# A two-layer GraphSAGE kernel: where the column of runs that cross partitions is worked on

## The chip, the cores and the metric

The kernel runs on one core of a Trainium2 chip. The metric is the device time of one execution in microseconds (us), as a median over runs. The engines are TensorE (PE; PEld is its weight load), VectorE (DVE), ScalarE (ACT), GpSimd (POOL) and SyncE (SP), which here only issues DMAs. Each engine takes its instructions in order from a queue of its own; they meet through semaphores.

## The reference

There are 100,000 nodes of 256 features in float32 and 125,000 edges: 12,500 random ones in both directions and a self loop for each node, sorted by destination.

```python
def _sage_conv(x, src, dst, Wl, bl, Wr, num_nodes):
    agg = segment_sum(x[src], dst)            # sum over the edges of a node
    cnt = segment_sum(ones, dst)
    mean = agg / maximum(cnt, 1.0)[:, None]
    out = mean @ Wl.T + bl + x @ Wr.T
    return out / maximum(norm(out), EPS)
h = relu(_sage_conv(x, src, dst, W1l, b1l, W1r, n))
h = _sage_conv(h, src, dst, W2l, b2l, W2r, n)
return layernorm(x + h)
```

## The kernel before

A node whose only edge is its self loop has itself as the mean, so both layers are one product each with the sum of the two weight matrices. The *sweep* (`dense_and_first`) does this for all nodes, 512 to a tile, three tiles (slots) to an iteration and six steps (two blocks of 128 nodes) in each. There are TRI = 65 whole iterations and a tail, `step(TRI, 0)`. It writes h to `h_all` and the finished rows to `out`.

The other nodes are found by `prepare_edges`. Each partition holds a run of 977 edges in order. The edges that matter are walked through in *columns*: a column holds one edge of each partition, a block has CB = 8 columns, and the inputs here give nb = 28 blocks. DVE keeps a running sum `acc` over a partition's edges, which starts again where the destination changes (`column_sum`, or `pair_sums` in the second layer). A column is then worked on in stages: `mean` on ACT (L472), `transposes` on PE into `ps_colT` (L480), `copy_transposed` on ACT to `colT` (L490), `products` on PE (L496), `norms` on ACT (L509), `inverse_norms` on DVE (L520), and the output, which in the first layer is ReLU on ACT (`finish`, L893) and a store on SP (`store_columns`, L700). These stages stand in the six steps of a sweep iteration, by the tables SUM, TURN, MULTIPLY and FINISH.

A node whose edges begin in one partition and end in a later one is in none of those columns. Its parts are put together in one more column, after the last block, that is, number `nb`: the sums of the ends are kept in `over_sum`; PE multiplies the 0/1 matrix `carry` with the last `acc`, to move a partition's open sum to the partition in which its run ends (L1145); DVE adds the two and the node's own row (`over_total`, L1151); then follow the same stages as above, for one column. Both layers do this. It needs the running sums of all blocks.

The order is written out by hand. `loops` (L614) lists the sweep for PE, ACT and DVE: iterations with the passes that sort the edges (np = 10 here), one in between, the first with columns, a loop of those (n1 = 28 in all), one that ends the last block, and then plain iterations up to TRI. Then come the tail and a `finale` that drains the residual and the layer norm of the last steps. Blocks that find no room beside the sweep (nb > n1) follow in a loop under an `If` (`alone`); here there are none, and the `If` is passed over. `counts` reads nb, n1 and np from `nb_i`, which L349 to L357 compute. Behind `loops` each engine has its part of the extra column: `over_column` on PE (L858), L963 to L967 on ACT, L1137 and L1138 on DVE, and on SP the store at L749, behind the last stores of h and out.

The block then ends, some semaphores are cleared, and the second layer runs (`second_layer`, L1162): for each pair of columns SP loads h of the node itself and x, POOL gathers h of the source, and DVE, ACT and PE work on four pairs at different stages (`stage`, L1201); POOL scatters the result into `out`. Behind its loop the engines finish the last block, a pair at a time. After this comes the extra column: L1328 on PE, L1375 to L1379 on ACT, L1469 to L1474 on DVE, and POOL scatters it at L1303.

Of the kernel before, what the change touches and what calls it, by code (L numbers as in the profile page):

```python
# [8 lines left out]
ALU = mybir.AluOpType  # L9
# [41 lines left out]
RECORDS, LATER_ROWS = 0, 3  # L51
HB = CB // 2
# [79 lines left out]
def prepare_edges(nc, first, v):  # L132
# [63 lines left out]
    with nc.Block() as block:  # L196
# [87 lines left out]
        def _(dve):  # L284
# [67 lines left out]
            then(ve.tensor_scalar(nbi[:], v["nb_i"][:, 4:5], -1.0, float(TRI - 3), ALU.mult, ALU.add))  # L352
# [202 lines left out]
def dense_and_first(nc, stack, v, b):  # L555
# [51 lines left out]

    def counts(eng):
        nb = eng.value_load(v["nb_i"][0:1, 0:1], min_val=1, max_val=MAXB)
        n1 = eng.value_load(v["nb_i"][0:1, 5:6], min_val=0, max_val=TRI - 5) + 1  # L610
        np = eng.value_load(v["nb_i"][0:1, 6:7], min_val=0, max_val=-(-MAXB // PASSES) - 1) + 1
        return nb, n1, np

    def loops(eng, step, finale=None, passes=None, between=None, block_end=None, alone=None):  # L614
# [30 lines left out]
        with eng.Fori(np + 2 + n1, TRI) as i:  # L645
            for k in range(PAIRS):
                step(i, k)
        step(TRI, 0)
        if finale:
            finale()  # L650
        if alone:
            with eng.If(nb > n1):
                with eng.Fori(n1, nb) as i:
                    alone(i)
                    if block_end:
                        for k in range(PAIRS):
                            block_end(k, i, nb)
        return nb
# [18 lines left out]
    with nc.Block() as block:  # L677
        @block.sync
        def _(sp):
# [20 lines left out]
            def store_columns(i, j, columns=2):  # L700

                for n in range(columns):
                    q = CB - 1 - j - n
                    rows = P * CB * i + P * (1 + q) if columns == 2 else 0
                    sp.wait_ge(s["drained"], CB * i + CB - 1 - q + 3)
                    sp.dma_start(h_all[bass.ds(HID0 + rows, P), :], b["col_out"][:, q, :]).then_inc(s["stored"][q], 16)

# [9 lines left out]
            def with_columns(i, now, before):  # L717
                for t in range(SLOTS):
                    whole_slot(i, t)
                    for k in (2 * t, 2 * t + 1):  # L720
                        for block, j in beside(FINISH, k, now, before):
                            store_columns(block, j)
# [22 lines left out]
            with sp.If(nb > n1):  # L745
                with sp.Fori(n1, nb) as i:
                    for j in range(0, CB, 2):
                        store_columns(i, j)
            store_columns(nb, 0, 1)  # L749
# [55 lines left out]
        def _(pe):  # L805
# [25 lines left out]
            def step(i, k, now=None, before=None, early=False):  # L831
# [9 lines left out]
                for block, j in beside(TURN, k, now, before):  # L841
                    col["transposes"](pe, block, j)
                    col["transposes"](pe, block, j + 1)
                pe.wait_ge(h_made, u + 1)
# [12 lines left out]
            nb = loops(pe, step, lambda: layer_2(TRI, 1, 0), alone=alone)  # L857
            over_column(pe, nb, s, b, v, nc, col)  # L858

        @block.scalar  # L860
        def _(act):
# [55 lines left out]
            def step(i, k, now=None, before=None, early=False):  # L917
# [15 lines left out]
                for block, j in beside(TURN, k, now, before):  # L933
                    col["mean"](act, block, j)
                    col["mean"](act, block, j + 1)
                    store_own(block, j)
                if k < PAIRS - 1 and not is_tail(i):
                    squares_1(i, k + 1)
                elif k == PAIRS - 1:
                    squares_1(i + 1, 0)  # L940
                delayed(act, i, k, 1, early, lambda: squares_2(i, k, (k + 1) % 2))
                for block, j in beside(MULTIPLY, k, now, before):
                    col["norms"](act, block, j)

            def alone(i):
                for pair in range(0, CB, 2):
# [5 lines left out]
                    finish(i, pair)  # L952

# [9 lines left out]
            col["mean"](act, nb, 0)  # L963
            col["copy_transposed"](act, nb, 0)
            store_own(nb, 0, 1)
            col["norms"](act, nb, 0, 1)
            finish(nb, 0, 1)  # L967
# [4 lines left out]
        def _(dve):  # L972
# [102 lines left out]
            def step(i, k, now=None, before=None, early=False):  # L1075
                u = PAIRS * i + k
                for block, j in beside(FINISH, k, now, before):
                    col["inverse_norms"](dve, block, j)
                delayed(dve, i, k, 2, early, lambda: residual(i, k, k % 2))
                delayed(dve, i, k, 3, early, lambda: normalise(i, k, (k + 1) % 2))  # L1080
                if not is_tail(i):
                    norm_1(u + 1)
                for block, columns in beside(SUM, k, now, None):
# [51 lines left out]
            nb = loops(dve, step, finale, passes, between, block_end, alone)  # L1135

            over_total(dve, nb, s, b, v, nc, col)  # L1137
            col["inverse_norms"](dve, nb, 0)  # L1138


def over_column(pe, nb, s, b, v, nc, col):

    pe.wait_ge(s["acc_made"], CB * nb)
    pe.wait_ge(s["copied"], CB * nb)
    nc.tensor.matmul(b["ps_colT"][1][:].rearrange("p h c -> p (h c)")[:, 0:D + 1], v["carry"][:], b["acc"][1][:],  # L1145
                     start=True, stop=True).then_inc(s["carried"], 1)
    col["transposes"](pe, nb, 0)
    col["products"](pe, nb, 0)
# [13 lines left out]
def second_layer(nc, stack, v, b):  # L1162
# [54 lines left out]
    with nc.Block() as block:  # L1217
# [91 lines left out]
        def _(pe):  # L1309
# [16 lines left out]
            stage(last + 1, 0, 2, pair_of("products"))  # L1326
            stage(last + 1, 1, 2, pair_of("products"))
            over_column(pe, last + 1, s, b, v, nc, col)  # L1328

        @block.scalar  # L1330
        def _(act):
# [36 lines left out]
            for pair in range(4):  # L1368
                if pair < 2:
                    stage(last + 1, pair, 2, pair_of("copy_transposed"))  # L1370
                if pair < 3:
# [3 lines left out]
            col["mean"](act, last + 1, 0)  # L1375
            col["copy_transposed"](act, last + 1, 0)
# [5 lines left out]
        def _(dve):  # L1382
# [86 lines left out]
            over_total(dve, last + 1, s, b, v, nc, col)  # L1469
# [29 lines left out]
```

## Time and profile before

| | us |
|---|---|
| Time, median of three runs (2980.2 to 2986.87) | 2981.43 |
| Time of the profiled execution | 2984.32 |
| Its span in the profile | 2982.2 |

In the span PE is busy for 2774.8 us, DVE for 2337.7, ACT for 2175.8 and POOL for 1598.5. The sweep's last row is at 2346.30, the second layer's first at 2351.11 (rows 5 below). A row of a timeline gives the start and the length of an instruction (or of several merged ones, x2), its engine and line, what it writes and reads, and, in brackets, how long the engine had been idle and what released it. SPq and ACTq rows are issues of DMAs, not their transfer. L12 is line 12 of the kernel before.

### The profile page before, as it was taken

The page shows a single profiled execution, that of the slowest core. Times are in us where ns is not written, and L with a number is a line of the kernel's source. Part 1 is how long each engine was busy: PE and PEld are TensorE (multiplying, and loading weights), DVE is VectorE, ACT ScalarE, POOL GpSimd, SP SyncE. Part 2 cuts the span into 40 slices and gives each one's busy share as a digit, 9 for nine tenths or more (in the row PEclk, how much of TensorE's full clock was granted, in tenths as well). Part 3 has the DMA queues.
Part 4 walks back from the last instruction along what each step waited for, and adds up shares of the span by engine and source line. Part 5 has one row for each costly group of instructions (what it writes and reads, how often), then busy time and mean ns, then how long its engine had stood idle before and what let it go on. Part 6 is the DMA issues. An engine that isn't in the chain of part 4 may idle for free. (4 is left out here: it accounts for less than half of the span.)

```text
span 2982.2 us, 66333 instructions
## 1 busy us (share of the span) xinstructions
PE 2774.8 (93%) x14458; PEld 2335.7 (78%) x14458; DVE 2337.7 (78%) x9172; ACT 2175.8 (73%) x8065; POOL 1598.5 (54%) x1654
## 2 busy tenths in 40 slices
PE   0999989999999999999999999999999698888886
PEld 0777768888888888888888888888888577777775
DVE  5799967777777777777777777777777699899986
ACT  0676757777777778777777777777777477777775
POOL 1000067777777777777766554543000277777775
PEclk9999999999999999999999999999999799999998
DMA  3566666777777777777777677767777456666663
GB/s 134 201 225 215 216 206 216 240 239 243 234 248 236 239 236 236 236 236 241 239 239 225 239 243 242 247 238 243 248 237 244 144 160 183 189 191 189 190 190 119
DMA packets 309503, 649.79 MB, mean 218 GB/s; under 512 B 63915, under 2 KB 180491, under 8 KB 308824
## 3 DMA queue, kind: packets, MB, share of 16 engines
q1 hardware_dynamic: 211056, 506.86, 49.1%
q0 software_dynamic: 64896, 111.94, 14.6%
q10 hardware_dynamic: 33512, 30.57, 3.0%
q8 instruction: 12, 0.20, 0.0%
q14 instruction: 27, 0.22, 0.0%
HBM read 354.98 MB, written 300.99 MB: 220 GB/s over the span
## 5 line engine op out<-in xcount | busy, mean ns | idle before, releaser
L763 POOL DMA_INDIRECT got<-edge_records,e_idx x232 | 232.1, 1000 | 398.5 <-DVE e_idx L993 328.3
L1258 POOL DMA_INDIRECT gathered<-h_all,get_idx x224 | 225.3, 1006 | 361.4 <-DVE get_idx L1427 292.7
L821 PE MATMUL ps_z1a<-w1s_sb,xT_tile 128*128 128x256 f32 x1568 | 371.8, 380 | 0.0
L821 PE MATMUL ps_z2a<-w2s_sb,hT 128*128 128x256 f32 x1568 | 370.4, 379 | 0.0
L821 PE MATMUL ps_z2b<-w2s_sb,hT 128*128 128x256 f32 x1560 | 369.6, 380 | 0.0
L821 PE MATMUL ps_z1b<-w1s_sb,xT_tile 128*128 128x256 f32 x1560 | 369.4, 380 | 0.0
L821 PEld LDWEIGHTS ps_z2a<-w2s_sb,hT 128*128 128x128 f32 x1568 | 298.2, 190 | 55.3
L821 PEld LDWEIGHTS ps_z2b<-w2s_sb,hT 128*128 128x128 f32 x1560 | 297.6, 191 | 55.3
L514 ACT ACTIVATE col_junk<-ps_col 128x256 bf16<-128x256 f32 x450 | 168.5, 380 | 233.0 <-PE ps_col L505 228.7
L821 PEld LDWEIGHTS ps_z1a<-w1s_sb,xT_tile 128*128 128x128 f32 x1568 | 299.1, 191 | 38.1
L821 PEld LDWEIGHTS ps_z1b<-w1s_sb,xT_tile 128*128 128x128 f32 x1560 | 297.1, 190 | 37.9
L1051 DVE BATCH_NORM_STATS2 stats<-o_tile 128x6 f32<-128x256 f32 x782 | 294.4, 418 | 13.4
L1066 DVE TENSOR_SCALAR o_tile<-o_tile,mv,rstd 128x256 f32<-128x256 f32 x782 | 291.9, 415 | 14.4
L776 POOL DMA_INDIRECT gathered<-x,src_i x224 | 217.0, 969 | 129.4 <-PE ps_colT L487 64.5
L1264 POOL DMA_INDIRECT out<-col_out,put_idx x224 | 237.9, 1062 | 82.5 <-issue 62.7
L485 PE MATMUL ps_colT<-ident,mean 128*128 128x128 f32 x900 | 180.0, 282 | 99.6 <-ACT mean L477 99.6
L780 POOL DMA_INDIRECT redirect<-slot_i,put_i x224 | 231.3, 1033 | 68.3 <-issue 66.8
L797 POOL DMA_INDIRECT r_got<-redirect,r_idx x224 | 214.2, 956 | 88.7 <-issue 66.2
L778 POOL DMA_INDIRECT own<-x,dst_i x224 | 216.8, 968 | 69.4 <-issue 68.5
L407 DVE RECIPROCAL q<-rt 128x2 f32<-128x2 f32 x782 | 124.7, 160 | 158.2 <-ACT rt L878 107.9
L847 PE MATMUL ps_hT<-ident,h_tile 128*128 128x128 f32 x1564 | 237.6, 275 | 7.4 <-ACT h_tile L924 6.4
L427 DVE SCALAR_TENSOR_TENSOR acc<-acc,cur,gathered 128x257 f32<-128x257 f32 x448 | 215.2, 480 | 35.2 <-DMA gathered<-h_all,get_idx 23.0
(176 smaller groups left out, 7028.9 us busy)
## 6 DMA issues: line engine op xcount, KB each, us to landing
xT_tile<-xT SPq DMA_DIRECT2D x195, 512.0 KB, 5.0
x_tile<-x SPq DMA_DIRECT2D x195, 512.0 KB
h_all<-h_tile SPq DMA_DIRECT2D x195, 512.0 KB
out<-o_tile SPq DMA_DIRECT2D x195, 512.0 KB, 3.0
self_x<-own ACTq DMA_DIRECT2D x225, 128.0 KB
h_all<-col_out SPq DMA_DIRECT2D x225, 128.0 KB
own<-h_all SPq DMA_DIRECT2D x225, 128.0 KB
x_own<-self_x SPq DMA_DIRECT2D x225, 128.0 KB
```

Of the source, the lines that this page charges most:

```text
L427: ve.scalar_tensor_tensor(b["acc"][par][:], b["acc"][1 - par][:], cur[:, 2, q:q + 1], b["gathered"][:, q, :], ALU.mult, ALU.add).then_inc( ...
L763: nc.gpsimd.indirect_dma_start(got[:, q, :], None, v["recs"], bass.IndirectOffsetOnAxis(v["e_idx"][:, q:q + 1], 0)).then_inc(rec_got, 16)
L776: nc.gpsimd.indirect_dma_start(b["gathered"][:, q, 0:D], None, x, bass.IndirectOffsetOnAxis(v["src_i"][:, q:q + 1], 0)).then_inc(s["gather ...
L778: nc.gpsimd.indirect_dma_start(b["own"][:, q, 0:D], None, x, bass.IndirectOffsetOnAxis(v["dst_i"][:, q:q + 1], 0)).then_inc(s["own"][q], 16)
L780: nc.gpsimd.indirect_dma_start(v["redirect"], bass.IndirectOffsetOnAxis(v["put_i"][:, q:q + 1], 0), v["slot_i"][:, q:q + 1], None, bounds_ ...
L797: nc.gpsimd.indirect_dma_start(r_got[:, q:q + 1], None, v["redirect"], bass.IndirectOffsetOnAxis(r_idx[:, q:q + 1], 0)).then_inc(r_found, 16)
L821: last = te.matmul(z[:, r, :], aT[:, r, h, :], w[:, h, :], start=False, stop=(r == 1 and h == H - 1))
L847: last = te.transpose(ps_hT[:, r, h * P:(h + 1) * P], ht[k // 2][:, 2 * (k % 2) + r, h * P:(h + 1) * P], ident[:])
L1051: last = ve.bn_stats(stats[:, r, :], ot[t][:, j + r, :])
L1066: last = ve.tensor_scalar(ot[t][:, j + r, :], ot[t][:, j + r, :], mv[:, par, r, 0:1], rstd[:, r:r + 1], ALU.subtract, ALU.mult)
L1258: nc.gpsimd.indirect_dma_start(b["gathered"][:, q, 0:D], None, table, bass.IndirectOffsetOnAxis(get_idx[j // HB][:, q % HB:q % HB + 1], 0) ...
L1264: nc.gpsimd.indirect_dma_start(out, bass.IndirectOffsetOnAxis(put_idx[j // HB][:, q % HB:q % HB + 1], 0), b["col_out"][:, q, :], None, bou ...
```

## The change

In the first layer the extra column's stages leave the places behind `loops` and stand in the six steps of the last whole iteration, TRI - 1, which is written out behind the loop (`total` is nb there, else None): the carry product in step 0 (PE), `over_total` in step 1 (DVE), mean and the store of the own row in step 2 (ACT), transposes in step 3 (PE), copy (ACT), products (PE) and norms (ACT) in step 4, inverse norm (DVE) and ReLU (ACT) in step 5. SP's store keeps its place behind the last stores. The leftover blocks under their `If` move in front of that iteration, their stores go from SP to ACT, and n1 is at most one less.

In the second layer the carry product stands behind the products of the last block's pair 4, `over_total` behind DVE's output of pair 2, mean behind ACT's copies of pair 6, and the copy in front of the norms of pair 6.

```diff
@@ -49,6 +49,7 @@
 RECORDS, LATER_ROWS = 0, 3
+CARRY = 0
 HB = CB // 2
@@ -349,7 +350,7 @@
             then(ve.tensor_scalar(v["nb_i"][:, 6:7], v["nb_i"][:, 4:5], -1.0, None, ALU.add))
-            then(ve.tensor_scalar(nbi[:], v["nb_i"][:, 4:5], -1.0, float(TRI - 3), ALU.mult, ALU.add))
+            then(ve.tensor_scalar(nbi[:], v["nb_i"][:, 4:5], -1.0, float(TRI - 4), ALU.mult, ALU.add))
             then(ve.tensor_tensor(v["nb_i"][:, 1:2], nbi[:], v["nb_i"][:, 0:1], ALU.min))
@@ -605,9 +606,17 @@
+    def store_columns(eng, i, j, columns=2):
...
+        for n in range(columns):
+            q = CB - 1 - j - n
+            rows = P * CB * i + P * (1 + q) if columns == 2 else 0
+            eng.wait_ge(s["drained"], CB * i + CB - 1 - q + 3)
+            eng.dma_start(h_all[bass.ds(HID0 + rows, P), :], b["col_out"][:, q, :]).then_inc(s["stored"][q], 16)
...
         nb = eng.value_load(v["nb_i"][0:1, 0:1], min_val=1, max_val=MAXB)
-        n1 = eng.value_load(v["nb_i"][0:1, 5:6], min_val=0, max_val=TRI - 5) + 1
+        n1 = eng.value_load(v["nb_i"][0:1, 5:6], min_val=0, max_val=TRI - 6) + 1
         np = eng.value_load(v["nb_i"][0:1, 6:7], min_val=0, max_val=-(-MAXB // PASSES) - 1) + 1
@@ -642,12 +651,9 @@
         with_columns(np + 1 + n1, None, n1 - 1)
-        with eng.Fori(np + 2 + n1, TRI) as i:
+        with eng.Fori(np + 2 + n1, TRI - 1) as i:
             for k in range(PAIRS):
                 step(i, k)
-        step(TRI, 0)
-        if finale:
-            finale()
         if alone:
@@ -655,6 +661,11 @@
                             block_end(k, i, nb)
+        for k in range(PAIRS):
+            step(TRI - 1, k, total=nb)
+        step(TRI, 0)
+        if finale:
+            finale()
         return nb
@@ -697,14 +708,6 @@
             whole = (slice(0, P), slice(0, JT), slice(0, D))
-            def store_columns(i, j, columns=2):
...
-                for n in range(columns):
-                    q = CB - 1 - j - n
-                    rows = P * CB * i + P * (1 + q) if columns == 2 else 0
-                    sp.wait_ge(s["drained"], CB * i + CB - 1 - q + 3)
-                    sp.dma_start(h_all[bass.ds(HID0 + rows, P), :], b["col_out"][:, q, :]).then_inc(s["stored"][q], 16)
@@ -719,7 +722,7 @@
                         for block, j in beside(FINISH, k, now, before):
-                            store_columns(block, j)
+                            store_columns(sp, block, j)
@@ -742,11 +745,7 @@
             sp.dma_start(tail(out), ot[0][part]).then_inc(o_out[0], 16)
-            with sp.If(nb > n1):
-                with sp.Fori(n1, nb) as i:
-                    for j in range(0, CB, 2):
-                        store_columns(i, j)
-            store_columns(nb, 0, 1)
+            store_columns(sp, nb, 0, 1)
             for q in range(CB):
@@ -828,7 +827,7 @@
-            def step(i, k, now=None, before=None, early=False):
+            def step(i, k, now=None, before=None, early=False, total=None):
                 u = PAIRS * i + k
@@ -841,6 +840,12 @@
                     col["transposes"](pe, block, j + 1)
+                if total is not None and k == CARRY:
+                    carry_over(pe, total, s, b, v, nc, 0)
+                if total is not None and k == CARRY + 3:
+                    col["transposes"](pe, total, 0)
+                if total is not None and k == CARRY + 4:
+                    col["products"](pe, total, 0)
                 pe.wait_ge(h_made, u + 1)
@@ -854,8 +859,7 @@
             layer_1(0, 0)
-            nb = loops(pe, step, lambda: layer_2(TRI, 1, 0), alone=alone)
-            over_column(pe, nb, s, b, v, nc, col)
+            loops(pe, step, lambda: layer_2(TRI, 1, 0), alone=alone)
@@ -914,7 +918,7 @@
-            def step(i, k, now=None, before=None, early=False):
+            def step(i, k, now=None, before=None, early=False, total=None):
                 u = PAIRS * i + k
@@ -934,6 +938,13 @@
                     store_own(block, j)
+                if total is not None and k == CARRY + 2:
+                    col["mean"](act, total, 0)
+                    store_own(total, 0, 1)
+                if total is not None and k == CARRY + 4:
+                    col["copy_transposed"](act, total, 0)
+                if total is not None and k == CARRY + 5:
+                    finish(total, 0, 1)
                 if k < PAIRS - 1 and not is_tail(i):
@@ -941,6 +952,8 @@
                     col["norms"](act, block, j)
+                if total is not None and k == CARRY + 4:
+                    col["norms"](act, total, 0, 1)
@@ -950,6 +963,7 @@
                     finish(i, pair)
+                    store_columns(act, i, pair)
@@ -960,11 +974,6 @@
             nb = loops(act, step, finale, alone=alone)
-            col["mean"](act, nb, 0)
-            col["copy_transposed"](act, nb, 0)
-            store_own(nb, 0, 1)
-            col["norms"](act, nb, 0, 1)
-            finish(nb, 0, 1)
             for q in range(CB):
@@ -1072,14 +1081,18 @@
-            def step(i, k, now=None, before=None, early=False):
+            def step(i, k, now=None, before=None, early=False, total=None):
                 u = PAIRS * i + k
...
                     col["inverse_norms"](dve, block, j)
+                if total is not None and k == CARRY + 5:
+                    col["inverse_norms"](dve, total, 0)
                 delayed(dve, i, k, 2, early, lambda: residual(i, k, k % 2))
...
                     norm_1(u + 1)
+                if total is not None and k == CARRY + 1:
+                    over_total(dve, total, s, b, v, nc, col)
                 for block, columns in beside(SUM, k, now, None):
@@ -1132,20 +1145,15 @@
-            nb = loops(dve, step, finale, passes, between, block_end, alone)
...
-            over_total(dve, nb, s, b, v, nc, col)
-            col["inverse_norms"](dve, nb, 0)
...
-def over_column(pe, nb, s, b, v, nc, col):
+            loops(dve, step, finale, passes, between, block_end, alone)
...
+def carry_over(pe, nb, s, b, v, nc, early):
...
     pe.wait_ge(s["acc_made"], CB * nb)
-    pe.wait_ge(s["copied"], CB * nb)
+    pe.wait_ge(s["copied"], CB * nb - early)
     nc.tensor.matmul(b["ps_colT"][1][:].rearrange("p h c -> p (h c)")[:, 0:D + 1], v["carry"][:], b["acc"][1][:],
                      start=True, stop=True).then_inc(s["carried"], 1)
-    col["transposes"](pe, nb, 0)
-    col["products"](pe, nb, 0)
@@ -1324,8 +1332,10 @@
             stage(last + 1, 0, 2, pair_of("products"))
+            carry_over(pe, last + 1, s, b, v, nc, 2)
             stage(last + 1, 1, 2, pair_of("products"))
-            over_column(pe, last + 1, s, b, v, nc, col)
+            col["transposes"](pe, last + 1, 0)
+            col["products"](pe, last + 1, 0)
@@ -1368,12 +1378,14 @@
                     stage(last + 1, pair, 2, pair_of("copy_transposed"))
+                if pair == 1:
+                    col["mean"](act, last + 1, 0)
+                if pair == 2:
+                    col["copy_transposed"](act, last + 1, 0)
                 if pair < 3:
...
                 normalise(last, 2 * pair)
-            col["mean"](act, last + 1, 0)
-            col["copy_transposed"](act, last + 1, 0)
             col["norms"](act, last + 1, 0, 1)
@@ -1466,7 +1478,8 @@
                     stage(last + 1, pair, 3, output_and_rows)
-            over_total(dve, last + 1, s, b, v, nc, col)
+                if pair == 0:
+                    over_total(dve, last + 1, s, b, v, nc, col)
             norms(0)(last + 1, 0)
```

## Rows read from the trace of the kernel before

**Rows 1.** The page: busy time, share of the span and instructions by engine.
```profile
PE 2774.8 (93%) x14458; PEld 2335.7 (78%) x14458; DVE 2337.7 (78%) x9172; ACT 2175.8 (73%) x8065; POOL 1598.5 (54%) x1654
```

**Rows 2.** Windows: length, busy us by engine, granted clock, DMA share, GB/s.
```profile
1640.00:1700.00 60.00, 60.00 (x309) 51.39 (x309) 41.22 (x164) 46.98 (x190) 30.88 (x39) 1.00 0.67 237
```

**Rows 3.** Timeline of SP: start, us, engine, line, op; one slot's x load.
```profile
1109.46 0.35 SPq L712 DMA_DIRECT2D x_tile<-x  x1
...
1153.59 0.35 SPq L712 DMA_DIRECT2D x_tile<-x  x1
...
2192.38 0.35 SPq L712 DMA_DIRECT2D x_tile<-x  x1
...
2218.31 0.35 SPq L712 DMA_DIRECT2D x_tile<-x  x1
```

**Rows 4.** Waits of DVE, 1700 to 2320: us in total, times, longest.
```profile
DVE q L407 <- ACT rt L878: 98.0, 143, 0.8
```

**Rows 5.** Timeline, the sweep's end (in brackets idle time and its end).
```profile
2329.36 1.71 PEld L821 LDWEIGHTS ps_z2a<-w2s_sb,hT 128*128 128x128 f32 x8
...
2331.09 0.41 PEld L1145 LDWEIGHTS ps_colT<-acc,carry 128*128 128x128 f32 x2
...
2331.31 0.60 PE L1145 MATMUL ps_colT<-acc,carry 128*128 128x257 f32 x2
...
2336.85 0.43 DVE L1155 TENSOR_TENSOR acc<-ps_colT,over_sum 128x257 f32<-128x257 f32 x1
...
2337.30 0.44 SPq L744 DMA_DIRECT2D out<-o_tile  x1
...
2346.30 0.35 SPq L706 DMA_DIRECT2D h_all<-col_out  x1
...
2351.11 0.27 DVE L1384 MEMSET acc<- 128x257 f32 x1 [5.34 <-PEq L536]
```

**Rows 6.** Windows at the sweep's end, columns as in rows 2.
```profile
2339.00:2340.00 1.00, 0.98 (x4) 0.58 (x4) 0.00 (x0) 0.00 (x0) 0.00 (x0) 0.50 0.29 82
2347.00:2348.00 1.00, 0.00 (x0) 0.00 (x0) 0.00 (x0) 0.00 (x0) 0.00 (x0) 0.50 0.41 139
```

**Rows 7.** Timeline, the second layer's end.
```profile
2954.61 0.28 PE L503 MATMUL ps_col<-bias,ones 128*128 128x256 bf16 x1
...
2954.82 0.17 DVE L1433 CAST put_idx<-kept 128x4 int32 x1
...
2954.93 0.39 ACT L514 ACTIVATE col_junk<-ps_col 128x256 bf16<-128x256 f32 x1
...
2956.12 0.17 DVE L407 RECIPROCAL col_q<-col_rt 128x2 f32<-128x2 f32 x1 [1.13 <-ACT col_rt L518]
...
2956.80 1.09 ACT L1353 ACTIVATE col_out<-col_out,shift,rstd 128x256 f32<-128x256 f32 x2 [0.52 <-DVE shift L1418]
...
2958.49 0.38 ACT L514 ACTIVATE col_junk<-ps_col 128x256 bf16<-128x256 f32 x1 [0.24 <-PE ps_col L505]
...
2959.32 0.17 DVE L407 RECIPROCAL col_q<-col_rt 128x2 f32<-128x2 f32 x1 [0.67 <-ACT col_rt L518]
...
2962.50 0.43 DVE L1155 TENSOR_TENSOR acc<-ps_colT,over_sum 128x257 f32<-128x257 f32 x1
...
2962.60 1.09 ACT L1353 ACTIVATE col_out<-col_out,shift,rstd 128x256 f32<-128x256 f32 x2 [0.43 <-DVE shift L1418]
...
2963.95 0.51 ACT L477 ACTIVATE mean<-sum,inv 128x256 f32<-128x256 f32 x1 [0.27 <-DVE inv L448]
...
2965.67 0.59 ACT L494 COPY colT<-ps_colT 128x512 f32<-128x512 f32 x1 [1.21 <-PE ps_colT L487]
...
2966.80 0.97 POOL L1264 DMA_INDIRECT out<-col_out,put_idx  x1 [0.30 <-issue]
...
2970.16 0.38 ACT L514 ACTIVATE col_junk<-ps_col 128x256 bf16<-128x256 f32 x1 [3.90 <-PE ps_col L505]
...
2974.99 0.97 POOL L1303 DMA_INDIRECT out<-col_out,f_put  x1 [7.21 <-ACT col_out L1353]
```

## The prediction

> **What bounds the kernel now.** I read the page first, for which engine carries the span: TensorE (PE) is busy for 93% of it [rows 1]. The sweep fills the first three quarters and is PE's: in a stretch that holds the last iteration with column work and the first code after it, PE is busy for 60.00 of 60.00 us, at a granted clock of 1.00 [rows 2]. So whatever is put into the sweep costs what PE needs for it, as long as the other engines keep their slack, and nothing is gained in it by moving work between engines. Next I asked for the time of one iteration, from the issue of a slot's x load to the same issue an iteration later: 1153.59 - 1109.46 = 44.13 us with eight columns beside it, 2218.31 - 2192.38 = 25.93 us in the plain ones at the end [rows 3]. The plain iteration is the place to which the cross-partition column moves; VectorE (DVE) idles there too, 98.0 us in 143 waits, 0.69 us in each step of 4.32 us [rows 4].
>
> Then I read the two places where the column is worked on today, in order of time. At the sweep's end DVE takes the carried sum at 2336.85, after its last normalise; the column's store goes out at 2346.30, and the second layer's first instruction starts at 2351.11 [rows 5]. Between 2336.85 and 2346.30 there is nothing but this column: a chain of single instructions over four engines, with PE at the lower of its two clocks (0.50, 1.2 GHz) [rows 6]. The second layer's end looks the same: acc at 2962.50, then mean, transposed copy, square, and the last scatter at 2974.99, while the last scatter of ordinary columns was issued at 2966.80 [rows 7]. Both chains are latency that is paid in full.
>
> **The sweep's part of the change.** It removes the chain behind the finale. The column's store now stands on SP right behind the store of the last output rows, which is issued at 2337.30 and takes 0.44 us of the queue [rows 5]; all that the column needs is long done. In the old order the column's store is at 2346.30: 2346.30 - 2337.74 = 8.56 us earlier.
>
> What it adds is the same work in iteration TRI-1, the carry product, mean, transposes, copy, products, norms and ReLU, one or two stages in each of six steps. On PE: one column costs (44.13 - 25.93) / 8 = 2.28 us of a full PE [rows 3], which holds the column's four transposes, its bias and its eight product instructions. The carry product is two instructions of 257 columns; 0.60 us from the first start to the last end with one lasting 0.38 puts them 0.22 apart, so it takes 0.43 us of the engine [rows 5]. Together 2.71 us. Everything behind it, the finale too, is later by that much. The carry product leaves the finale, but nothing waited for PE there.
>
> DVE in step 1: from the start of acc to what it releases on ACT, 2963.95 - 2962.50 = 1.45 us, with 0.69 us idle in the step [rows 4, 7]. It runs over by 0.8 us, and the next steps' idle time takes that back; behind it in DVE's queue stands the residual, for which PE waits only two buffers later. I take nothing. ScalarE (ACT) has a mean (0.5 us) in step 2, a copy of 0.59 and norms of 1.2 in step 4 [rows 7], at the places where a column iteration has them twice, and there PE did not stop [rows 2]. The waits: over_total in step 1 waits for PE's step 0, mean in step 2 for DVE's step 1, the transposes in step 3 for ACT's step 2; each was done a step, some 4.3 us, before. Only copy, products and norms meet in one step; behind PE's wait for the copy stand the transposes of h and layer 1, in the order that the column iterations have. Their 2.28 us per column contains what that costs. ACT's own store to self_x (one issue) and SP's store move too; SP passes no `If` any more. For all of this together I take nothing and keep as bounds -0.5 us (the column overlaps a little better than the 2.28) and +2.6 us.
>
> The end of the block is set by the last landing, and the stores in front of the column's need their time. Traffic of the tail's stores is nearly over in 2339 to 2340 (DMA share 0.29), that of the column's store falls in 2347 to 2348 (0.41, 139 GB/s) [rows 6]. Counted by data, the stores end at about 2339.4 + 2.71 and 128 KB more take some 0.4 us: 2342.5 in place of 2347.8, a gain of 5.3. Counted by issues: 8.56 - 2.71 = 5.85. I take 5.5 us. The 4.81 us from the store's issue to the second layer's first instruction [rows 5] (landing, the barrier, the cleared semaphores) stay.
>
> The new `If` around the leftover blocks now stands in front of the last iteration, and its body is jumped over there. The rows show that jump at its old place: PE's weight load of the last layer_2 ends at 2329.36 + 1.71 = 2331.07, and the next one, behind the skipped body, starts at 2331.09 [rows 5]. I cost it at nothing, with an upper bound of 3 us from the gap 2351.11 - 2347.8, which holds a whole change of block. The Trainium skill's page "Runtime: NRT & Kernel Launch", section "Instruction fetch mechanics", speaks against this: a taken branch whose target is outside the pages held makes the engine fetch before it goes on. By that rule the sweep's gain would shrink by the fetch; the row at the old place shows no such stall.
>
> **The second layer's part.** Nothing is added or removed; five steps move in front of work of the last block, and I follow the three queues [rows 7].
> - DVE reaches over_total after put_idx, at 2954.82 + 0.17 = 2954.99; PE's carry product now stands behind column 5's products, where those of column 6 began at 2954.61, and ends within 0.4 to 0.6 us of that, so it costs DVE nothing or 0.2. From acc to the mean's start took 2963.95 - 2962.50 = 1.45 us, so the mean starts at 2956.44 and ends at 2956.95. ACT's norms of the pair 4 stand behind it and started at 2954.93: later by 2.05 us.
> - PE: ACT's square that waited for column 7's products started at 2958.49, so they ended there; they are later by the carry's 0.43, and with the column's four transposes, 0.22 apart as the carry's two, 2959.8 is reached. ACT ends its normalise at 2956.80 + 1.09 + 2.05 = 2959.94, then copies for 0.59, to 2960.53. Squares to DVE's reciprocal took 2956.12 - 2954.93 = 1.19 us; so DVE's is at 2961.74 in place of 2959.32. The last pair of ordinary columns is 2.42 us late.
> - ACT ends that pair's normalise at 2962.60 + 1.09 + 2.42 = 2966.11, and the column's square follows at once in place of 2970.16. Its products have run from 2960.6; even at the low clock, 3.9 us as before, they end at 2964.5. Gain 4.0 us.
> - GpSimd (POOL) issues the last ordinary scatter at 2966.80 + 2.42, ends it at 2970.2, and the column's comes at 2974.99 - 4.02 = 2970.97, so the queue does not bind, by 0.5 us with its usual step of 0.3.
>
> I take 4.0 us; bounds are 1.5 (both waits on ACT cost twice what I have) and 5.5 (some of the 2.42 goes because a wait was slack).
>
> **Sum.** 5.5 + 4.0 = 9.5 us of the profiled execution's 2984.3 (span 2982.2), 0.32%. The median of the runs shown is 2981.43; that gives 2971.9 us.
>
> **Rivals.**
> - *A stall at the new branch or in the unrolled iteration.* For it: PE is in full flow there, while the old place [rows 5] lies in the finale, where PE's work is thin and its sequencer could run ahead. Against: new code in the stretch from 1640 shows no idle PE [rows 2]. By the upper bound of 3 us: 9.5 - 3 = 6.5, 2975.0 us. It is also what the skill's rule in the page named above would give.
> - *The second layer gives back its gain.* The column's mean and copy stand in ACT's queue before the norms of two ordinary pairs. If the carry product came late at DVE (own rows late, or PE behind), each microsecond would be paid twice. Against: own's row load is on SP behind loads that are long done, and PE was not late for any pair. With 1.5 in place of 4.0: 7.0, 2974.5; with nothing at all 2976.
> - *No change.* The block's end would be bound by the tail's stores and not by the column's, or the profile's latency is hidden otherwise. Against: the DMA shares show an empty stretch between the two [rows 6]. About 2980.
> - *Slower.* PE starves in the last iteration: its transposes and products wait on ACT in the middle of a step, and its clock falls to 1.2 GHz, as it is after the pauses at the sweep's end [rows 6]. Its 4.32 us step is all PE time, so each step at that clock costs 4.32 more. From 9.5 / 4.32 = 2.2 steps on the change loses; with four it gives +7.8, 2989 us. Against: the same order of work runs twice per step at a clock of 1.00 [rows 2].
>
> **How the numbers follow.** Forecast 0.64; the stall 0.13; the second layer gives back 0.10; no change 0.08; slower 0.05. What a measurement can tell from no change is 0.2%, 6 us, so 2975.5 divides faster from same. The forecast with its own spread of 2 us is nearly all faster (0.62), of the stall and the given-back half each (0.11); the rest is same, 0.22. Low end: 5.85 + 5.5 + 0.5 and the runs' own scatter of 2 us, 2967.5. High end: it must take in both partial losses, 2978.
>
> **What would show it.** After the change: no instruction of the column between the finale's last normalise and the second layer; the last store's issue about 0.5 us behind that of the output tail; from the x load of iteration 63 to the finale 2.7 us more, with PE still without idle time; the second layer's first instruction 5.5 us earlier. At the end, ACT's mean right ahead of the norms of pair 4 and the copy right ahead of those of the last pair, the last ordinary scatter some 2.4 us later against the block's start, and the column's scatter 1.8 us behind it in place of 8.2. It would be wrong if PE shows idle time before the last iteration or a clock under 1.00 in it, or if the column's scatter waits on something other than ACT.

## The result

The changed kernel takes 2968.05 us (median of six, 2964.97 to 2970.02) against 2980.89 us (six, 2977.36 to 2986.87): 12.8 us less, a ratio of 0.9955 with an interval of 0.9942 to 0.9968. It is faster, as forecast, and by a third more than the 9.5 us (0.9968) of the forecast. Timed again on another occasion, with more runs on either side, the same kernel gave 0.9971 (0.9960 to 0.9982), 8.6 us. Which of the two is the change's is the first question that the experiments had to answer.

The page of the changed kernel: busy time by engine, and the slices of PE's granted clock.

```profile
PE 2769.5 (93%) x14458; PEld 2334.9 (79%) x14458; DVE 2337.9 (79%) x9172; ACT 2172.6 (73%) x8065; POOL 1594.4 (54%) x1654
PEclk9999989999999999999999999999999899999999
```

The instruction counts of [rows 1] are the same and no share has moved by more than a point. The change acts in two places. I read them by distances inside one trace, so that what happened before does not count.

**The sweep's end.** Three more rows from the timeline of the kernel before: the x load from which I count, an iteration ahead of the last one, the start of the last layer_2, and DVE's last normalise.

```profile
2296.10 0.35 SPq L712 DMA_DIRECT2D x_tile<-x  x1
...
2329.36 0.39 PE L818 MATMUL ps_z2a<-bias,ones 128*128 128x512 bf16 x1 [1.20 <-ACT hT L915]
...
2336.14 0.74 DVE L1066 TENSOR_SCALAR o_tile<-o_tile,mv,rstd 128x256 f32<-128x256 f32 x2
```

The same stretch of the changed kernel, in its timeline. The extra column's carry product (L1155), sum (L1163), mean (L478), products (L504) and ReLU (L903) now stand inside the last iteration:

```profile
2294.20 0.35 SPq L715 DMA_DIRECT2D x_tile<-x  x1
...
2300.23 0.60 PE L1155 MATMUL ps_colT<-acc,carry 128*128 128x257 f32 x2
...
2305.04 0.43 DVE L1163 TENSOR_TENSOR acc<-ps_colT,over_sum 128x257 f32<-128x257 f32 x1
...
2307.54 0.51 ACT L478 ACTIVATE mean<-sum,inv 128x256 f32<-128x256 f32 x1
...
2318.39 0.27 PE L504 MATMUL ps_col<-bias,ones 128*128 128x256 bf16 x1
...
2322.50 0.48 ACT L903 ACTIVATE col_out<-ps_col,col_rn 128x256 f32<-128x256 f32 x1
...
2330.11 0.39 PE L817 MATMUL ps_z2a<-bias,ones 128*128 128x512 bf16 x1 [1.20 <-ACT hT L919]
...
2335.97 0.18 DVE L1064 BATCH_NORM_AGGREGATE mv<-stats 128x2 f32<-128x6 f32 x1 [0.21 <-issue]
...
2337.21 0.73 DVE L1075 TENSOR_SCALAR o_tile<-o_tile,mv,rstd 128x256 f32<-128x256 f32 x2
...
2337.97 0.64 SPq L747 DMA_DIRECT2D out<-o_tile  x1
...
2338.74 0.60 SPq L615 DMA_DIRECT2D h_all<-col_out  x1
...
2344.38 0.27 DVE L1396 MEMSET acc<- 128x257 f32 x1 [6.43 <-PEq L537]
```

From the x load to the last layer_2 it was 2329.36 - 2296.10 = 33.26 us and is 2330.11 - 2294.20 = 35.91: 2.65 us more, the price on PE. From the x load to the second layer's first instruction it was 2351.11 - 2296.10 = 55.01 us [rows 5] and is 2344.38 - 2294.20 = 50.18: **4.83 us gained**. In the added work PE does not stop and its clock stays at 1.00, as a row of its windows shows (window, length, busy us by engine, granted clock, DMA share, GB/s):

```profile
2294.20:2324.00 29.80, 29.80 (x154) 25.56 (x153) 21.61 (x88) 23.40 (x96) 0.00 (x0) 1.00 0.61 214
```

**The second layer's end.** I count from the transposes of the last pair of ordinary columns, in the timeline of the kernel before:

```profile
2949.82 0.44 PE L485 MATMUL ps_colT<-ident,mean 128*128 128x128 f32 x2 [0.65 <-ACT mean L477]
```

and of the changed kernel, with its over_total, mean, the norms of pair 4, copy, products, DVE's reciprocal of pair 6, the column's own square, the last ordinary scatter and the column's:

```profile
2940.24 0.44 PE L486 MATMUL ps_colT<-ident,mean 128*128 128x128 f32 x2 [0.82 <-ACT mean L478]
...
2945.57 0.43 DVE L1163 TENSOR_TENSOR acc<-ps_colT,over_sum 128x257 f32<-128x257 f32 x1 [0.17 <-PE ps_colT L1155]
...
2947.02 0.51 ACT L478 ACTIVATE mean<-sum,inv 128x256 f32<-128x256 f32 x1 [1.57 <-DVE inv L449]
...
2947.44 0.36 ACT L515 ACTIVATE col_junk<-ps_col 128x256 bf16<-128x256 f32 x1
...
2950.27 0.56 ACT L495 COPY colT<-ps_colT 128x512 f32<-128x512 f32 x1
...
2950.89 0.28 PE L504 MATMUL ps_col<-bias,ones 128*128 128x256 bf16 x1 [1.34 <-ACT colT L495]
...
2951.92 0.17 DVE L408 RECIPROCAL col_q<-col_rt 128x2 f32<-128x2 f32 x1 [0.79 <-ACT col_rt L519]
...
2956.20 0.36 ACT L515 ACTIVATE col_junk<-ps_col 128x256 bf16<-128x256 f32 x1
...
2959.40 0.97 POOL L1272 DMA_INDIRECT out<-col_out,put_idx  x1 [0.30 <-issue]
...
2961.01 0.97 POOL L1311 DMA_INDIRECT out<-col_out,f_put  x1 [0.65 <-issue]
```

The column's scatter was 2974.99 - 2949.82 = 25.17 us behind the transposes [rows 7] and is 2961.01 - 2940.24 = 20.77: **4.40 us gained**. From there to the end of the span it is 7.2 us in both.

The two places make 9.23 us. The spans of the two traces differ by 14.0; the rest lies in code that both kernels have. Of it 1.90 us is there at that x load (2296.10 against 2294.20), and 2.85 us is in the second layer's blocks, from its first instruction to the last pair's transposes, 598.71 us before and 595.86 after. There DVE waits for gathers; the rows (total us, times, longest) are from the waits in that stretch, first of the kernel before, then of the changed one:

```profile
DVE acc L427 <- DMA gathered<-h_all,get_idx: 23.0, 51, 4.1
```

```profile
DVE acc L428 <- DMA gathered<-h_all,get_idx: 19.6, 42, 4.0
```

### The profile page after: what moved, and what is told of

Its sections match the earlier page's. It is cut to its first block and busy times, and to the rows that moved or that the text cites. A ratio compares the mean times of both kernels' runs of the same rounds, so it can differ in the third digit from the quotient of the medians.

```text
span 2968.2 us, 66298 instructions
## 1 busy us (share of the span) xinstructions
PE 2769.5 (93%) x14458; PEld 2334.9 (79%) x14458; DVE 2337.9 (79%) x9172; ACT 2172.6 (73%) x8065; POOL 1594.4 (54%) x1654
## 5 line engine op out<-in xcount | busy, mean ns | idle before, releaser
L919 ACT COPY hT<-ps_hT 128x512 f32<-128x512 f32 x391 | 223.9, 573 | 24.4 <-PE ps_hT L852 13.0
```

The source lines that it names most:

```text
L919: se.copy(hT[:].rearrange("p r h c -> p (r h c)"), ps_hT[:].rearrange("p r c -> p (r c)")).then_inc(hT_copied, 1)
```

## Experiments

**1. The change timed again** (no edit).

> The changed kernel again, against the kernel before on the same chip. In the two traces the places that the change touches give 4.8 us (sweep's last iteration to the second layer's first instruction) and 4.4 us (last transposes to the end), 9.2 us; the medians differed by 12.8. Theory T5 (the rest is the scatter of gathers in code that both kernels share): the ratio comes near 0.9969 and its interval holds it. Rival R5 (the change also speeds up something outside the two places): the ratio stays near 0.9957, 12.8 us, and its interval leaves 0.9969 out.

The ratio was 0.9971, interval 0.9960 to 0.9982: it holds 0.9969, the forecast of T5, and leaves R5's 0.9957 out. Its trace repeats the changed kernel's distances, 50.19 us at the sweep's end and 20.79 at the second layer's, while the stretch with equal code took 598.04 us, not 595.86. In all traces of this study that stretch takes 594.75 to 598.71 us, in no order that follows the edits. DVE's waits for gathers in it go with its length: 17.9 us in all in the shortest, 23.0 in the longest. So T5 is borne out: the change is worth about 9 us, and the 3 to 4 us beyond it in the first comparison are of the size of the scatter in shared code. What made them is not shown. From the first timing to the second the changed kernel's median rose from 2968.05 to 2972.25 us, while that of the kernel before stayed (2980.89 and 2980.83). And the times alone leave more room than the distances: the first interval, 0.9942 to 0.9968, ends just short of 0.9969, and what both intervals hold is 0.9960 to 0.9968, 9.5 to 12 us.

**2. Each half alone.** The sweep's part alone, with the second layer's order as before:

```diff
-            carry_over(pe, last + 1, s, b, v, nc, 2)
             stage(last + 1, 1, 2, pair_of("products"))
+            carry_over(pe, last + 1, s, b, v, nc, 0)
...
-                if pair == 1:
-                    col["mean"](act, last + 1, 0)
-                if pair == 2:
-                    col["copy_transposed"](act, last + 1, 0)
...
+            col["mean"](act, last + 1, 0)
+            col["copy_transposed"](act, last + 1, 0)
             col["norms"](act, last + 1, 0, 1)
...
-                if pair == 0:
-                    over_total(dve, last + 1, s, b, v, nc, col)
+            over_total(dve, last + 1, s, b, v, nc, col)
```

> Only the sweep's part: the first layer's extra column in iteration TRI-1, the second layer in the old order. T5: 4.8 us faster than the kernel before, ratio 0.9984; in its trace 50.2 us from the x load to the second layer's first instruction, and 25.2 us from the last transposes to the column's scatter, as before. R5: 8 us or more faster, ratio under 0.9975.

0.9980 (0.9971 to 0.9989), 6 us, with 0.9984 inside. The interval reaches below R5's 0.9975 too, so here the distances decide: 50.17 us from the x load to the second layer. The second layer's end was 24.76 us and not 25.17. Its timeline shows why:

```profile
2941.80 0.44 PE L486 MATMUL ps_colT<-ident,mean 128*128 128x128 f32 x2 [0.47 <-ACT mean L478]
...
2960.20 1.49 PE L506 MATMUL ps_col<-w2r_sb,colT 128*128 128x256 f32 x4
...
2966.56 0.97 POOL L1311 DMA_INDIRECT out<-col_out,f_put  x1 [6.81 <-ACT col_out L1363]
```

The second half of the column's product instructions takes 1.49 us; in the kernel before the same four took 1.91. PE's clock rose in the middle of them (0.50 granted up to 2961.0, 1.00 from 2961.3), in this trace and not in that of before, with the same 5.6 us of idle PE ahead.

The second layer's part alone is the kernel before with `second_layer` of the changed one (and `over_column` written as its three calls).

> Only the second layer's part; the sweep as before. T5: 4.4 us faster than the kernel before, ratio 0.9985; in its trace 55.0 us from the x load to the second layer's first instruction and 20.8 us from the last transposes to the column's scatter. R5: 8 us or more, ratio under 0.9975.

0.9985 (0.9976 to 0.9994), 4.3 us, which leaves out R5; 55.01 and 20.77 us in its trace, to 0.01 us what was expected. The halves' distances add up to the whole: 4.84 + 4.40.

**3. Is the sweep's price PE's time?** The column's PE work of step 4 a second time:

```diff
                 if total is not None and k == CARRY + 4:
...
+                    for h in range(H):
+                        te.transpose(b["ps_colT"][1][:, h, :], b["mean"][0][:, h * P:(h + 1) * P], ident[:])
...
+                    te.matmul(z, ones3[:], bias3[:, 0, 0, :], start=True, stop=False)
+                    for h in range(2 * H):
+                        te.matmul(z, b["colT"][0][:, h, :], (W["w1l_sb"] if h < H else W["w1r_sb"])[:, h % H, :],
...
                     col["products"](pe, total, 0)
```

> The changed kernel, with the extra column's four transposes, bias and four products issued a second time on PE in step 4 of the last whole iteration, into buffers that are free; results unchanged. Theory T4 (the sweep is PE's, and the moved column costs what PE needs for it): from the x load of the iteration before to the finale's last normalise it takes 2.3 us more than in the changed kernel. Rival R4 (ACT's or DVE's added instructions are the price, and PE has slack): under 0.5 us more.

From its timeline:

```profile
2295.08 0.35 SPq L715 DMA_DIRECT2D x_tile<-x  x1
...
2340.36 0.74 DVE L1086 TENSOR_SCALAR o_tile<-o_tile,mv,rstd 128x256 f32<-128x256 f32 x2
...
2347.54 0.27 DVE L1407 MEMSET acc<- 128x257 f32 x1 [6.44 <-PEq L537]
```

2340.36 - 2295.08 = 45.28 us to the finale's last normalise, 43.01 in the changed kernel: 2.27 more, and 2347.54 - 2295.08 = 52.46 in place of 50.18, 2.28. That is the 2.28 us per column of [rows 3] to a hundredth. T4 stands: PE has no slack there. That the ACT and DVE work which moved along adds nothing on PE's path follows from the sum, since 2.28 + 0.43 is already more than the 2.65 measured.

**4. Who sets the block's end now?** SP's store of the column ahead of the tail's stores:

```diff
+            store_columns(sp, nb, 0, 1)
             part = (slice(0, TP), slice(0, 2), slice(0, D))
...
-            store_columns(sp, nb, 0, 1)
             for q in range(CB):
```

> The changed kernel, with SP's store of the first layer's extra column moved ahead of the tail's last stores of h and out; it waits only for work that ends some 15 us before. Theory T1 (the block's end is now set by the last stores in SP's queue and their landing, so the column's store behind them costs queue and transfer time): the finale's last normalise to the second layer's first instruction, 6.44 us in the changed kernel (2337.94 to 2344.38), becomes about 5.8. Rival R1 (the end was fixed by the barrier and the semaphores, not by the stores): it stays 6.4. Nothing else moves.

```profile
2335.74 0.73 DVE L1075 TENSOR_SCALAR o_tile<-o_tile,mv,rstd 128x256 f32<-128x256 f32 x2
...
2335.99 0.34 SPq L615 DMA_DIRECT2D h_all<-col_out  x1
...
2337.22 0.45 SPq L748 DMA_DIRECT2D out<-o_tile  x1
...
2342.61 0.27 DVE L1396 MEMSET acc<- 128x257 f32 x1 [6.13 <-PEq L537]
```

From the end of the last normalise (0.73 us long) it is 2342.61 - 2336.47 = 6.14 us in place of 6.44. T1's direction is right and its size half: 0.30 us. The tail's own store of out, which waits for the finale's work, is the last one now, and from its issue to the second layer it is 5.39 us.

How the end of the data and the end of the block go together, the windows show (columns as in [rows 2]), first two of the changed kernel, then one of the kernel before:

```profile
2340.50:2341.00 0.50, 0.00 (x0) 0.00 (x0) 0.00 (x0) 0.00 (x0) 0.00 (x0) 0.50 0.63 217
2341.00:2344.00 3.00, 0.00 (x0) 0.00 (x0) 0.00 (x0) 0.00 (x0) 0.00 (x0) 0.50 0.00 0
```

```profile
2347.60:2347.70 0.10, 0.00 (x0) 0.00 (x0) 0.00 (x0) 0.00 (x0) 0.00 (x0) 0.50 0.09 21
```

The stores' data ends at 2341.0 and the second layer starts 3.4 us later, at 2344.38. In the kernel before the data ended at 2347.7, also 3.4 us ahead of 2351.11, and in this variant at 2339.4, 3.2 us ahead. So in these three traces the block ends a nearly fixed time behind the last data, while from the last issue it is 5.64, 4.81 and 5.39 us.

**5. The order on ACT in the second layer.** The mean behind the norms of pair 4:

```diff
-                if pair == 1:
-                    col["mean"](act, last + 1, 0)
...
                 if pair < 3:
                     stage(last + 1, pair, 3, norms)
+                if pair == 1:
+                    col["mean"](act, last + 1, 0)
                 deviation(last, 2 * pair)
```

> The changed kernel, with the second layer's extra mean on ACT put behind the norms of pair 4 in place of ahead of them. Theory T2 (the ordinary pairs are late because ACT stands in its queue waiting for the extra column's inverse): the norms of pair 4 start right behind the two copies, the last pair's output comes some 1 us earlier against the block's last transposes, and so does the extra column's scatter: from the last transposes to that scatter 19.8 us in place of 20.8. Rival R2 (the queue of POOL or DVE's over_total sets the end): 20.8 stays.

```profile
2944.60 0.39 ACT L515 ACTIVATE col_junk<-ps_col 128x256 bf16<-128x256 f32 x1
...
2946.28 0.51 ACT L478 ACTIVATE mean<-sum,inv 128x256 f32<-128x256 f32 x1 [0.52 <-DVE inv L449]
...
2959.60 0.97 POOL L1311 DMA_INDIRECT out<-col_out,f_put  x1 [0.64 <-issue]
```

The norms start at 2944.60, 5.11 us behind the transposes (2939.49), where they stood in the kernel before, and the column's scatter is 20.11 us behind them: 0.66 us gained, not 1.0. ACT's norms no longer wait, but DVE does over_total ahead of their reciprocal and ACT still waits for the inverse before the deviation of pair 2. So ACT's order was most of it; what the expectation left out is this remainder. The last pair is still 1.5 us later than in the kernel before.

One place further, behind the normalise of pair 2:

> The changed kernel, with the second layer's extra mean on ACT behind the normalise of pair 2, one place later than in the variant that gained. T2: ordinary pairs are no later by the mean; the transposes wait on PE for it, the copy stands ahead of the norms of pair 6 and is later, so what the mean gives the copy takes: from the last transposes to the column's scatter 20.1 to 20.6 us. Rival (only DVE's over_total delays the pairs): 20.8 as in the changed kernel.

```diff
                 normalise(last, 2 * pair)
+                if pair == 1:
+                    col["mean"](act, last + 1, 0)
```

20.29 us: inside T2's range, 0.48 better than the changed kernel and 0.18 worse than one place ahead. The mean is no longer in front of the norms of pair 4 or the normalise of pair 2, though that normalise still waits 0.82 us for DVE (0.52 in the kernel before). Now ACT waits 0.75 us for the transposes before the copy.

The copy behind the normalise of pair 4:

```diff
-                if pair == 2:
-                    col["copy_transposed"](act, last + 1, 0)
...
                 normalise(last, 2 * pair)
+                if pair == 2:
+                    col["copy_transposed"](act, last + 1, 0)
```

> The changed kernel, with the second layer's extra copy on ACT put behind the normalise of pair 4 in place of ahead of the norms of pair 6. T2: the last pair is 0.5 us earlier, the extra column's scatter too, from the last transposes to that scatter 20.3 us in place of 20.8, if PE's products then run at the full clock; they start some 2 us later. Rival R3 (PE has been idle for longer and runs the products at the lower clock, so they end behind ACT's last normalise): the scatter comes as late as before or up to 1 us later.

```profile
2956.91 0.56 ACT L495 COPY colT<-ps_colT 128x512 f32<-128x512 f32 x1
...
2957.52 0.28 PE L504 MATMUL ps_col<-bias,ones 128*128 128x256 bf16 x1 [4.18 <-ACT colT L495]
...
2958.60 1.91 PE L506 MATMUL ps_col<-w2r_sb,colT 128*128 128x256 f32 x4
...
2965.39 0.97 POOL L1311 DMA_INDIRECT out<-col_out,f_put  x1 [1.70 <-ACT col_out L1363]
```

The scatter comes 2965.39 - 2944.03 = 21.36 us behind the transposes, 0.59 later than in the changed kernel. R3 holds. PE had been idle for 4.18 us, the products began at the full clock and it fell to 1.2 GHz under way (1.00 granted up to 2958.25, 0.50 from 2958.50; the last four took 1.91 us in place of 1.03), and they ended at 2960.5, a microsecond behind ACT's last normalise. The changed kernel's early copy costs the ordinary pairs 0.5 us and keeps PE's idle time at 1.34 us, at a clock that stays.

**6. The branch.** The changed kernel without the `If` over the leftover blocks:

> The changed kernel without the branch over the leftover blocks (nb <= n1 for these inputs, so the body is never run). Theory T9 (the jump costs nothing on any engine): from the x load to the second layer's first instruction 50.2 us as in the changed kernel. Rival R9 (the taken jump makes an engine fetch, as the rule on instruction fetch would have it): some 0.3 us or more less, in PE's part or in the 0.21 us by which DVE stands still between two aggregates of the finale.

```profile
2290.85 0.35 SPq L708 DMA_DIRECT2D x_tile<-x  x1
...
2332.23 0.25 DVE L1057 BATCH_NORM_AGGREGATE mv<-stats 128x2 f32<-128x6 f32 x2
...
2340.69 0.27 DVE L1389 MEMSET acc<- 128x257 f32 x1 [6.42 <-PEq L537]
```

2340.69 - 2290.85 = 49.84 us in place of 50.18: 0.34 less, R9's figure and not T9's. PE's part is as before; what went is a pause of DVE in the finale: the two aggregates are one group of 0.25 us here, and two in the changed kernel, with 0.21 us of idle time between them that nothing released (the row at 2335.97). As two such instructions otherwise overlap by 0.1 us, it makes all that follows 0.32 us late. The pause is in all nine traces that have the branch at its new place and in none of the other three. It is not at the jump but some 35 us behind it (PE's first work behind the jump is at 2300.23), and taking the `If` out also moves all later code; so whether it is the jump or where the code comes to lie is not settled. The Trainium skill's page "Runtime: NRT & Kernel Launch", section "Instruction fetch mechanics", speaks of a stall at a jump to code that is not held; PE shows none in this case, being busy for 29.80 of 29.80 us over the jump.

**7. Both variants that gained, together** (experiments 4 and 5, mean behind the norms):

> The changed kernel with both variants that gained in their traces: SP's store of the column ahead of the tail's last stores, and the second layer's mean on ACT behind the norms of pair 4. If both gains (0.3 and 0.66 us) stand beside each other, 1.0 us less than the changed kernel in the two places: 49.9 us and 20.1 us. A time can hardly tell it from the changed kernel; against the kernel before 10.2 us by T5, ratio 0.9966.

0.9965 (0.9952 to 0.9977); 49.89 and 20.12 us in its trace, so both gains, 0.3 and 0.65, stand beside each other. Against the changed kernel's 0.9971 of the same occasion its interval can't tell it apart; its distances can, by 0.95 us.

## Why the prediction came out as it did

- *The sum.* Forecast 9.5 us, in the traces 9.23, in the second timing 8.6, in the first 12.8. That 9.5 and 9.23 are so close is in part luck: the sweep's term was 0.67 us too large and the second layer's 0.40 too small. The first timing is past the forecast by 3.3 us, and what it has beyond the two places is in no step of the prediction. Its allowance for the runs' scatter, 2 us, was too small: in code that both kernels share the traces differ by 4.0 us in the second layer's blocks alone.
- *The step that failed* is the end of the block in the sweep's term, 5.5 us against 4.83. The prediction moved the column's store up behind the tail's stores and kept the 4.81 us from its issue to the second layer as they were. The store did come as much earlier as forecast against the last normalise (8.63 us, forecast 8.56), but from its issue to the second layer it is now 5.64 us. Of the 0.83 us more, 0.25 is the issue itself (0.60 us in place of 0.35), and the rest is data: it has to land behind that of the tail's stores, and the block ends 3.4 us behind the last data in both kernels (experiment 4). The count by data, 5.3, had this; the count by issues, 5.85, did not, and taking the middle between the two was the mistake. The other part of the miss is DVE's finale, 0.32 us longer than before by the pause of experiment 6, which the prediction had at nothing. PE's 2.71 was 2.65, right and for the reason given (experiment 3).
- *The second layer's term*, 4.0 against 4.40. The chain of delays was right in its order, and its sizes close: the mean 6.78 us behind the transposes (6.62 forecast), the norms of pair 4 2.09 us late (2.05), the column's square right behind ACT's last normalise. The last pair was 2.18 us late and not 2.42, as here ACT started an instruction that waits for nothing some 0.1 us before the one ahead had ended: the copy of 0.56 us moved the next start by 0.47. The column's square is 4.38 earlier. Products at the high clock, as guessed; The row of the column's scatter names no release by ACT any more, which the prediction had as a sign of being wrong: POOL's last ordinary scatter ends at 2960.37, just behind ACT's output at 2960.14. But from the start of that output to the scatter it is 1.47 us, and 1.48 before, so POOL's queue costs nothing.
- *The rivals.* The stall at the branch: 0 on PE, at most 0.34 us in the finale. The second layer giving back its gain: no, by its part alone in experiment 2. No change: no, though its mechanism is there in small, since the tail's stores now hold the end of the block: with the column's store out of their way only 0.3 us more is gained (experiment 4). Slower: no, PE kept 1.00 over the last iteration. The mechanism of this rival, a clock lost by waiting on ACT, did appear in experiment 5, in the other layer and with the copy placed later.

## What to carry to other kernels

A chain of single instructions behind a loop costs its whole latency; inside the loop's last iteration it costs what the busiest engine needs for it, which the trace gives as the difference of two iteration times over the number of units. When such steps go into the queues of engines that wait in order, each place is worth a look on its own: a step that waits ahead of ordinary work delays it, one that comes too late can leave TensorE idle long enough to lose its clock (4.18 us of idle time did so here, 1.34 us did not). Where the last thing in a block is a store, ask when the data of all stores ends, and not only when the moved one is issued. For a gain of a few microseconds, measure distances inside one trace between the places touched, as the time of whole runs scatters by as much as the gain.

## What the runs showed that was not expected

- In code that both kernels share, 594.75 to 598.71 us pass between the second layer's start and its last pair in the twelve traces, while with the changed order the distances behind it repeat to 0.02 us (20.77, 20.77, 20.78, 20.79). From the start of the span to the x load from which I count it is 2289.66 to 2296.10 us; the two lowest are of experiments on another chip.
- After 5.6 us of idle time PE's products ran wholly at 1.2 GHz in one trace (1.91 us for the last four instructions) and partly faster in another (1.49 us): 0.4 us of the end, with the same order of work.
